# Attention with a routed feed-forward on one core: the last selection of k ahead of the second normalisation's transposes, gate product and scores half a unit later

## What was changed

In unit 3 the selection of k for the last sequence of the chunk takes the shared bank ahead of the second normalisation's transposes, and the transposes go behind `mask_and_max(3)`. The gate product moves from the end of unit 3 into unit 4, ahead of `mask_and_max(4)`. The copies out of the bank move with them on the Scalar Engine, the high part of the normalised x goes behind `exp(4)`, the Vector Engine's `expert_scores` go from unit 4 to unit 5, and the Pool Engine's `x2t_low` from unit 4 to unit 5. Chunk 0 has no chunk before it, so there only the selection and its copy move. In chunk 6 the first of the two sums `places` comes ahead of the gate product.

```diff
@@ USES, the shared bank's order (second, as an example)
-            "second": [..., "selk2", "xt", "x2t", "gate", "selk3", "selq3", "q", "k", ...
+            "second": [..., "selk2", "xt", "selk3", "x2t", "gate", "selq3", "q", "k", ...
@@ Pool Engine
-                    if u == 4 and prev:
+                    if u == 5 and prev:
                         x2t_low(c - 1)
@@ Scalar Engine, ahead of exp(c, u)
-                    if u == 3 and prev:
-                        copy_x2t(c - 1)
-                    if u == 4:
+                    if u == 3:
                         stack_k(c, 3)
+                    if u == 4 and prev:
+                        exp_gate(c - 1)
@@ Scalar Engine, behind exp(c, u)
                     if u == 3 and prev:
-                        exp_gate(c - 1)
+                        copy_x2t(c - 1)
+                    if u == 4 and prev:
                         high_x2t(c - 1, after(c, "x2t"))
                     if u == 4:
                         stack_q(c, 3)
@@ Vector Engine
-                    if u == 4 and prev:
+                    if u == 5 and prev:
                         expert_scores(c - 1, after(c, "gate"))
-                    if u == 5 and prev:
                         group_scores()
@@ Tensor Engine, ahead of mask_and_max(c, u)
-                    if u == 3 and prev:
-                        x2_transpose(c - 1, at("x2t"))
-                    if u == 4:
+                    if u == 3:
                         select_k(c, 3, at("selk3"))
+                    if u == 4 and prev:
+                        gate(at("gate"))
@@ Tensor Engine, behind mask_and_max(c, u)
                     if u == 3 and prev:
-                        gate(at("gate"))
+                        x2_transpose(c - 1, at("x2t"))
                     if u == 4:
                         select_q(c, 3, at("selq3"))
```

## The program it belongs to

```python
x = x + attention(layernorm(x), ctx, ctx, mask)      # 16 heads of 8, scores over 128 keys, masked softmax
x = x + ffn(layernorm(x))

# ffn, per token t
scores = sigmoid(x @ gate_w.T)                       # 64 experts
choice = scores + gate_bias                          # 8 groups of 8 experts
group_scores = sum(top_k(choice in a group, 2))      # the best 4 groups stay
idx = top_k(masked choice, 8)                        # 8 experts for a token
w = scores[idx] / sum(scores[idx]) * 2.5
out = sum_e w[e] * (silu(x @ Wg[e].T) * (x @ Wu[e].T)) @ Wd[e].T + shared expert
```

## Baseline

| | |
|---|---|
| runs | 905.49 us median, 904.21 to 909.44 |
| the profiled execution | 909.2 us, of which the span from first to last instruction is 907.4 |
| Tensor Engine (PE) busy | 822.6 us, 91% |
| Vector Engine (DVE) busy | 744.7 us, 82% |
| Scalar Engine (ACT) busy | 538.8 us, 59% |
| Pool Engine (POOL) busy | 505.7 us, 56% |
| mean granted clock of the Tensor Engine | 0.973 |

### Profiler output for the unedited kernel

The page is one execution under the profiler, slowest core; times in us unless marked ns, Lnnn a source line. Parts: engine busy times, 40 slices in busy tenths (PEclk is TensorE's granted clock), DMA queues, the critical chain, the costliest instruction groups (busy, mean ns, idle before and its releaser), DMA issues. The chain is left out here.

```text
span 907.4 us, 23355 instructions
## 1 busy us (share of the span) xinstructions
PE 822.6 (91%) x8125; PEld 523.6 (58%) x8125; DVE 744.7 (82%) x1497; ACT 538.8 (59%) x1022; POOL 505.7 (56%) x609
## 2 busy tenths in 40 slices
PE   5988999999888889889999999998999999999996
PEld 3555656556554555445555988998754544454443
DVE  1457776878888767899998999876889999989996
ACT  4665556555664446345565666666667666667664
POOL 6246647465764575777774000000288888888762
PEclk9999898989999879999999999999999999999998
DMA  5046537171620318411114999999311121111110
GB/s 164 14 124 167 155 89 207 45 203 57 195 65 11 150 52 113 93 48 49 49 50 101 182 225 228 235 223 236 114 38 39 38 62 38 50 39 50 48 29 23
DMA packets 160855, 93.01 MB, mean 103 GB/s; under 512 B 86455, under 2 KB 155255, under 8 KB 160503
## 3 DMA queue, kind: packets, MB, share of 16 engines
q1 hardware_dynamic: 152566, 74.95, 34.6%
q0 software_dynamic: 8192, 16.79, 6.6%
HBM read 28.01 MB, written 46.92 MB: 83 GB/s over the span
## 5 line engine op out<-in xcount | busy, mean ns | idle before, releaser
L906 ACT ACTIVATE v_z<-ps 128x512 f32<-128x512 f32 (+1 forms) x256 | 149.9, 586 | 71.4 <-PE ps L1746 43.4
L1679 PE MATMUL ps<-x2t_hi,w_hi 128*128 128x512 f16 x384 | 147.4, 384 | 10.6 <-DVE v_z L1226 7.4
L625 POOL DMA_INDIRECT slot_rows_in<-xrow,idx x128 | 133.3, 1042 | 38.4 <-issue 37.9
L692 POOL DMA_INDIRECT stage<-slot_rows_out,idx x128 | 128.5, 1004 | 32.4 <-issue 28.4
L1680 PE MATMUL ps<-x2t_lo,w_hi 128*128 128x512 f16 x384 | 146.0, 380 | 0.0
L1681 PE MATMUL ps<-x2t_hi,w_lo 128*128 128x512 f16 x384 | 145.9, 380 | 0.0
L1226 DVE TENSOR_TENSOR v_z<-v_z,ps 128x512 f32<-128x512 f32 x176 | 119.6, 680 | 13.3 <-PE ps L1681 7.2
L681 POOL TENSOR_TENSOR sel_s<-w_in,sel_s 128x512 f16<-128x512 f32 x30 | 35.1, 1169 | 169.6 <-ACT sel_s L912 163.0
L1002 DVE TENSOR_REDUCE negmax<-ps 128x8 bf16<-128x1024 f32 x64 | 78.2, 1223 | 55.1 <-PE ps L1450 49.0
L1248 DVE TENSOR_TENSOR w_in<-v_z,ps 128x512 f32<-128x512 f32 x176 | 119.8, 681 | 3.3 <-POOL k_st L681 1.4
L912 ACT ACTIVATE sel_s<-w_in 128x512 f16<-128x512 f32 (+1 forms) x128 | 80.1, 626 | 69.3 <-DVE w_in L1248 66.4
(11 more groups left out here) (225 smaller groups left out, 1938.2 us busy)
## 6 DMA issues: line engine op xcount, KB each, us to landing
slot_rows_in<-zeros SPq DMA_DIRECT2D x16, 1024.0 KB, 8.6
w_in<-w_all_dram SPq DMA_DIRECT2D x48, 184.0 KB, 3.1
slot_rows_out<-x2tf SPq DMA_DIRECT2D x16, 256.0 KB, 2.9
slot_rows_out<-xn SPq DMA_DIRECT2D x16, 256.0 KB, 2.7
slot_rows_out<-o_t SPq DMA_DIRECT2D x16, 256.0 KB, 3.9
slot_rows_out<-v_st SPq DMA_DIRECT2D x16, 256.0 KB, 2.9
stage<-x_dram SPq DMA_DIRECT2D x8, 256.0 KB, 3.8
stage<-ctx_dram SPq DMA_DIRECT2D x8, 256.0 KB, 2.8
```

Source lines behind the costliest of these rows:

```text
L625: g.indirect_dma_start(xs[:, :], bass.IndirectOffsetOnAxis(ap=idx[:, done:done + 1], axis=0), xrow[:, i, :], None).then_inc(s_scat[done % ...
L692: g.indirect_dma_start(gbuf[:, i % XB, k, :], None, ys[:, :], bass.IndirectOffsetOnAxis(ap=idx[:, done:done + 1], axis=0)).then_inc(s_gat[ ...
L906: a.activation(sg[rows, k, :], bank(k)[rows, :], ACT.Silu).then_inc(s_sg, 1)
L1679: t.matmul(out, w_hi[:, w_at], a, start=start, stop=False)
```

## Forecast, written ahead of the run

It took the Vector Engine's queue from unit 5 to 7, plus clock falls, to set a first-stage chunk. Terms 9.9 + 8.1 + 3.2 + 1.7 = 22.9 us on the profiled 909.2 gave 932.1, by the median 928; range 914 to 938.

## Measured

Run time went up by 2.4%.

The changed kernel takes 925.71 us, median of 5 runs (924.33 to 936.06), against 905.49: a ratio of 1.0244, 95% interval 1.0186 to 1.0302. The profiled execution is the longest of the five, 936.06 with a span of 934.3, at a mean granted clock of 0.953; the other four had 0.960 to 0.969. So the traces differ by more (26.9 us) than the medians (20.2).

The account below looks back on a forecast made before the run.

Parts of the forecast that it names:

- Selection for transposes in unit 3, worth nothing: Unit 3: both wait for the same copy and take 0.46 us; worth nothing, a tenth or two either way.
- Gate in unit 4, 0.14 us later: Unit 4: the gate costs 0.58 us more than the selection, unit 4 begins 0.44 earlier, so exp(4) comes 0.14 later.
- high_x2t, 0.62 us a chunk: Unit 4, between exp(4) and the copy of q: nothing hides its 0.62 us, so unit 6's scores start later.
- expert_scores, 2.55 us in the queue: Vector Engine, behind row_max(6): 2.55 us a chunk with the gap, ahead of group_scores and both late reductions.
- a wait of 2 us and more at each chunk's end: Sign: the Tensor Engine's L1447 waits this long for the reduction at each chunk's end, against 7.6 us in all before.
- group_scores, 3.2 us, with an upper bound of 8.7: Vector Engine: in chunks 2 to 4 it moves onto Pool Engine work and lengthens; 3.2 us taken, bounds -8.7 and 8.7.
- x2t_low between low_q and low_k, nothing beside the Vector chain, about 1 us a chunk alone: Pool Engine: low_k comes up to 1.16 + 0.75 us later; no more cost beside the late Vector chain, otherwise about 1.
- Chunk 7, 1.7 us later: Chunk 7: row_max(7) would end at 338.5, where the transposed maximum that needs it came at 336.88; 1.7 us.
- fewer falls: Rival, 0.14: selection's matmuls in unit 3 keep chunks 2, 3, 4 and 7 at 2.4 GHz; 12.5 us back, 916.
- The second stage as before: The second stage starts later and is otherwise as it was, its queues all issued behind the first stage.
- The number of falls unchanged: First stage: which chunks fall to the lower clock can't be told, so their number is kept and the sum holds.
- more falls: Rival, 0.13: unit 7's wait grows to some 3 us and the clock falls in three more chunks; 8 us, 936.

Follow-up runs that it names:

- e4: Changed kernel with expert_scores and x2t_low back in unit 4 and high_x2t behind the copy of q, leaving the bank's new order: 908.6 us, ratio 1.0021.
- e2: Changed kernel with only high_x2t moved, to behind the copy of q in unit 4: 926.6 us, ratio 1.0197.
- f2: Kernel before with only high_x2t moved, to between exp(4) and the copy of q: 913.6 us, ratio 1.0044.
- f1: Kernel before with only expert_scores moved, to unit 5 of the Vector Engine: 928.3 us, ratio 1.0221.
- e1: Changed kernel with only expert_scores back in unit 4: 912.5 us, ratio 1.0050.
- g1: e4 with copy_xnt ahead of norm_x2 on the Scalar Engine in unit 2: 905.2 us, ratio 0.9959.
- e3: Changed kernel with only the Pool Engine's x2t_low back in unit 4: 921.5 us, ratio 1.0142.
- f3: Kernel before with only x2t_low moved, behind low_q in unit 5: 926.5 us, ratio 1.0196.
- f4: Kernel before with expert_scores, x2t_low and high_x2t moved as in the change, the bank's old order kept: 943.1 us, ratio 1.0371.
- h1: Changed kernel with matmuls of no use filling four Tensor Engine waits in a chunk: 946.9 us, ratio 1.0434.
- h2: Kernel before with 22 matmuls of no use ahead of the second transposes in unit 3: 899.1 us, ratio 0.9913.
- h3: As h1, but the last filling is 24 matmuls into bank 2 behind exp(6), no longer waiting for norm_heads: 931.1 us, ratio 1.0285.

## Afterwards

### Why the prediction came out as it did, step by step

*Selection for transposes in unit 3, worth nothing.* The time of the order alone agrees (e4, 1.0021, with `high_x2t` behind the copy of q), and the wait for xnt is 7.5 us in both traces. But by the table it is a balance: some 5 us of queue against 3 of clock.

*Gate in unit 4, 0.14 us later.* In e2 and e4 unit 4 of chunk 2 is 4.53 us long, as before. It cost nothing at all.

*high_x2t, 0.62 us a chunk.* Alone it costs 0.52 us in unit 4 and 3.7 to 4.6 us in all (f2), against the 4.3 of the sum. In the changed kernel its return gives little or nothing (e2): there the Vector Engine's queue is late anyway.

*expert_scores, 2.55 us in the queue.* The place and the mechanism are as forecast: 3.58 us of idle ahead of `row_max(6)`, `expert_scores` right behind it, the reduction for unit 7 later by 2.95 in chunk 2. The size is another matter: its terms come to about 15 (2.55 in three chunks, 1.95 in three, 1.7 in chunk 7). Alone it costs a rest of 10.6 and 9 us of clock (f1); its return to the changed kernel takes the rest from 13.6 to 5.5 (e1), 8. By these rests the queue's part was over-sized by a third to a half. Nor was it even over the chunks: the forecast expected a wait of 2 us and more at each chunk's end, and the trace has 3.46 in chunks 5 and 6, 1.5 to 1.9 in chunks 1, 2 and 4, and none above 1 in chunk 3.

*group_scores, 3.2 us, with an upper bound of 8.7.* This step missed as a length. Over the chunks it took 27.9 us before and 39.7 after, 11.8 more. The bound took 5.3 us as the full length, so that only chunks 2 to 4 could grow; but chunks 1, 5 and 6 went from 5.20, 5.24 and 6.04 to 7.16, 8.09 and 8.01. In chunk 5 of the changed kernel (the Pool Engine below):

```profile
263.88 1.21 DVE L1042 TENSOR_TENSOR top_a<-scored 128x128 f32<-128x128 f32 x1
265.02 1.25 DVE L1043 TENSOR_TENSOR top_b<-scored 128x128 f32<-128x128 f32 x1
266.30 0.52 DVE L1046 TENSOR_TENSOR top_c<-top_a 128x64 f32<-128x64 f32 x1
266.75 0.21 DVE L1047 TENSOR_TENSOR top_d<-top_a 128x64 f32<-128x64 f32 x1
266.88 0.90 DVE L1048 TENSOR_TENSOR top_d<-top_b 128x64 f32<-128x64 f32 x1
```

```profile
263.78 1.16 POOL L580 TENSOR_TENSOR stage<-stage 128x512 f16<-128x512 f32 x1 [4.44 <-ACT stage L770]
264.90 1.21 POOL L591 TENSOR_TENSOR x2t_lo<-x2tf,x2t_hi 128x512 f16<-128x512 f32 x1
...
266.26 0.48 POOL L633 CAST w_hi<-w_in 128x368 f16<-128x368 f32 x1
266.82 0.88 POOL L635 TENSOR_TENSOR w_lo<-w_in,w_hi 128x368 f16<-128x368 f32 x1
```

Each instruction of 0.2 to 0.3 us ends with a Pool instruction that had begun just before it: 265.09 with 264.94, 266.27 with 266.11, 267.78 with 267.70. The one that fell between two of them (266.75) kept its 0.21. The Trainium skill, "SBUF — State Buffer", "Who interferes with whom", says that a Vector instruction with two SBUF inputs contends with a GpSimd instruction that reads SBUF, over a port that is an exclusive lock. The trace agrees (1.21 and 1.25 us beside such Pool instructions, 0.21 between them), and the forecast gave that rule too little weight. With `x2t_low` moved, the Pool Engine is at work almost without a gap where `group_scores` runs. But the length is not all on the path: g1 has 41.1 us of it and is no slower than before, and e3 took 7.6 us off it and only 2.6 off the rest.

*x2t_low between low_q and low_k, nothing beside the Vector chain, about 1 us a chunk alone.* About 1 a chunk is right for the queue (1.3 in chunk 4 of f3, a rest of 6.7), but the whole cost is 17.5 us, since the low clock comes on top. That it costs nothing beside the Vector chain holds only roughly: its return takes the changed kernel's rest from 13.6 to 11.0 and its loss from 20.2 to 14.4. And the cover doesn't exist on the old order: the rests of the three moves one by one, 10.6 + 3.7 + 6.7 = 21.0, are about what they are together, 20.9 (f4). The whole times overlap a little, 41.5 us one by one against 36.0 together, and by the rests that is in the low clock.

*Chunk 7, 1.7 us later.* It came out 2.9 us shorter: its fall in unit 3 is gone, at a mean clock of 0.95 instead of 0.86. That is the rival "fewer falls", true in its place (units 3 of chunks 2, 4 and 7) and outweighed elsewhere.

*The second stage as before.* From the end of chunk 7's window on, it took 562.25 us against 566.40, with the same busy times. From the last exponential to the end the kernels of this study took 565 to 571 us (h1 575), the changed one 565.2 and the one before 569.4; I found no cause for the differences, and they stay open. They are part of the rests above.

*The number of falls unchanged.* This missed: the first stage's trace has 15 from chunk 1 on where there were 5, most of them shorter. Over their runs the median low clock is 65 us, against 42 to 51 before: some 20 us more, 6 us of time by the slope, where the forecast had none. The rival "more falls" named the wait in unit 7; they came there and in units 4 and 5. At 8 us it was sized about right, but it was added to a queue that had been counted too dear.

So 928 against 925.7 isn't the sum it was made of. The forecast had 22.9 us of queue and contention and nothing of clock; the runs give 13.6 and about 6, by the slope. `x2t_low` and the falls were left out, `expert_scores` was over-sized, and the errors cancelled: that the number came out so close is luck. The place, the direction and the engine that holds the chain were as forecast.

### What to carry to other kernels

A small instruction that moves behind another on a lightly used engine still needs the question of who waits for the second one, and of what runs beside it on the shared port: 1.2 us of Pool work, moved alone, cost 17.5 us, more than half of it by the clock. Before counting a wait of 1 to 1.5 us of the Tensor Engine as only its length, look at the granted clock behind it; where another engine doesn't hold the chain, filling one such wait with matmuls of no use gave 0.9% (h2), and where one does, filling four gave nothing (h3). And where one kernel's runs spread, the line of their times against their granted clocks gives an estimate of what the clock is worth, and so of what is left for the queues.

### What the runs showed of the hardware that I had not expected

The instructions of `group_scores` grow from 0.2 or 0.3 us to 0.9 to 1.25 beside Pool instructions, nearly five times, and the eleven of them from 2.3 us to 8.1. Filling one wait of 1.5 us a chunk with matmuls of no use took the median low clock from 51 us to 22. And the spread of one kernel's times, 13 us in 55 runs of the kernel before, is mostly its clock: what is left around the line has a standard deviation of 1.1 us.
